# Eight gathers between the selectors of eight slots instead of four, and the combine that reads them four slots later

## The chip, the cores and the metric

One Trainium2 chip with 8 cores. Each core runs the same program on its own four of the 32 sequences, and the cores do not talk to each other. The metric is the time on the device in microseconds (us) of the slowest core; lower is better.

## The reference, cut to what matters

Four layers of attention and feed-forward, each with a residual and a layer norm. The change lies in the last one, a routed feed-forward with eight experts of which each token takes two:

```python
x = _layernorm(x + _L3_ffn_ref(x, ...), axis=-1)      # 32 x 256 tokens of 128, 1024 tokens per core

gout = x @ Wgate + bgate
topv, topi = jax.lax.top_k(gout, 2)
topw = jax.nn.softmax(topv, axis=-1)
combine = jnp.sum(jax.nn.one_hot(topi, 8) * topw[..., None], axis=-2)
x1 = x @ W1[e] + b1[e]; x2 = x @ W2[e] + b2[e]; z = x1 * x2          # for each expert e
g = z @ Wg[e] + bg[e]
o = g * jax.nn.sigmoid(g) * (z @ Wl[e] + bl[e])
y = o @ W3[e] + b3[e]
out = sum over e of combine[e] * y[e]
```

## The kernel before, in words

Every engine has its own hand-written instruction stream, and semaphores join them. In the last feed-forward (`ffn3` of TensorE, ScalarE and VectorE, `experts3` of GpSimd) a core takes its 1024 tokens in two halves of 512 (`STEPS` is 2, `TPI` is 4 tiles of 128 tokens in a half). GpSimd's `sort` scatters the two copies of each token's row to a table in HBM that is sorted by expert (`sorted3`), cut into 15 slots of 128 rows a half (`NS` is 15, `SLOTS` is 30). A slot belongs to one expert. All 30 slots run through one pipeline: TensorE does the first product (`first`, L1965 and L1967) of slot m, the gate product (`gate`, L1987 and L1991) of slot m-1 and the down product (`down`, L2011 and L2013) of slot m-2, with the transposes in between (`turn_slot` L1954, `turn_z` L1976, `turn_o` L2001). ScalarE takes the results out of PSUM (the silu is L1274, the result y is L1286), and VectorE multiplies (`product`, L2622; `gated`, L2633) and takes lower parts. The result of a slot goes to a table in HBM (`result3`) by SyncE's `keep_y` (L634).

GpSimd has two things to do in this pipeline. `select(n)` (L739) writes the one-hot row that picks the bias of slot n's expert; there are eight such buffers, so it waits for the down product of slot n-8 (`y_full` at n-7). The gathers (L729) fetch, for one tile t of 128 tokens and one of its two choices k, the 128 result rows of 512 bytes by an indirect DMA, whose descriptors GpSimd makes itself. The first gather of a half waits until all 15 results of the half are stored. VectorE's `combine(i)` (L2641, eight instructions) weights the gathered rows and adds them to the residual; it is put between the work of two slots for the first half and stands at the end for the second. What orders this work is only the order in which each stream is written: TensorE works through its queue in order, and so do VectorE and GpSimd.

The layer norm of both halves comes after the last slot, then the second half's gathers, its combine and its norm, and the stores.

Of the kernel before, what the change touches and what calls it, by code (L numbers as in the profile page):

```python
# [26 lines left out]
TPI = 4  # L27
# [45 lines left out]
NS = 2 * TOK // P + E3 - 1  # L73
# [6 lines left out]
def build(nc, d, out):  # L80
# [27 lines left out]
    def carve(region, *shape):  # L108

        n = int(np.prod(shape))  # L110
        base = place[region.name]
        assert base + n <= region.shape[1], (region.name, base + n)
        place[region.name] = base + n
        v = region[:, base:base + n]
        if len(shape) == 2:
            v = v.rearrange("p (a b) -> p a b", a=shape[0])
        if len(shape) == 3:
            v = v.rearrange("p (a b c) -> p a b c", a=shape[0], b=shape[1])
        return v
# [205 lines left out]
    yg3 = carve(mid, 2, TPI, P)  # L325
# [20 lines left out]
    index = small[:, 120:136].bitcast(U32).rearrange("p (i k t) -> p i k t", i=STEPS, k=2)  # L346
# [4 lines left out]
    result3 = [nc.dram_tensor(f"result{i}", (NS * P, P), F32, kind="Internal").ap() for i in range(STEPS)]  # L351
# [47 lines left out]
    def of(name, n):  # L399

        return sems["f3"][name], n + SHARED[name][2]
# [17 lines left out]
    def W(s, name, i, per, n):  # L419

        return s[name], (i + s["before"][name] if name in COMMON else i) * per + n

    def start(eng, l):

        if l != LAYERS[0]:
            eng.wait_ge(common["bn"], (sems[l]["steps before"] - 1) * TPI + 1)
# [65 lines left out]
    def kept(n, q):  # L492

        return len([m for m in range(n) if m % 4 == q])
# [157 lines left out]
    def _(pool):  # L652
# [24 lines left out]
        def inverse_std(s, i):  # L677

            pool.wait_ge(*W(s, "agg", i, TPI, TPI))
            pool.tensor_tensor(rstd[:, 0, :], mv[:, :, 1], epsc[:, :], op=ALU.add).then_inc(s["rstd_ready"], 1)  # L680
            pool.wait_ge(*W(s, "rstd_ready", i, 2, 1))
            pool.tensor_tensor(rstd[:, 1, :], rstd[:, 0, :], mhalf[:, :], op=ALU.pow).then_inc(s["rstd_ready"], 1)
# [26 lines left out]
        def sort(i, t):  # L709

            s = sems["f3"]
            if i == 0 and t == 0:
                pool.wait_ge(slots_zeroed, 16 * STEPS)
            pool.wait_ge(*of("index", i + 1))
            for k in range(2):
                pool.indirect_dma_start(sorted3[i][:, :], bass.IndirectOffsetOnAxis(index[:, i, k, t:t + 1], 0),
                                        xres[:, i * TPI + t, :], None).then_inc(s["sorted"], 16)

        def experts3():

            s = sems["f3"]
            def gather(i, t):
                if t == 0:
                    for q in range(4):
                        pool.wait_ge(s[f"y_stored{q}"], 16 * kept((i + 1) * NS, q))
                    if i:
                        pool.wait_ge(*of("summed", i * 2 * TPI))
                for k in range(2):
                    pool.indirect_dma_start(yg3[:, k, t, :], None, result3[i][:, :],  # L729
                                            bass.IndirectOffsetOnAxis(index[:, i, k, t:t + 1], 0)).then_inc(s[f"gathered{t // 2}"], 16)  # L730

            def select(n):
                i, k = divmod(n, NS)
                pool.wait_ge(*of("expert", i + 1))
                if n == 0:
                    pool.wait_ge(*W(sems["a3"], "t_full", STEPS - 1, 2, 1 + 2))
                if n >= 8:
                    pool.wait_ge(*of("y_full", n - 7))
                pool.tensor_scalar(sel3[:, n % 8, :], whose_all[i][:, k:k + 1].broadcast_to([P, P]), row_id, None,  # L739
                                   ALU.is_equal).then_inc(s["sel"], 1)  # L740

            for n in range(SLOTS):
                if NS > n >= 8 and n - 8 < TPI:
                    sort(1, n - 8)
                if NS + 7 <= n < NS + 7 + TPI:
                    gather(0, n - NS - 7)
                select(n)
            inverse_std(s, 0)
            for t in range(TPI):
                gather(1, t)  # L750
            inverse_std(s, 1)

        for l in LAYERS:
            s = sems[l]
# [22 lines left out]
            if l == "f3":  # L777
                for t in range(2, TPI):
                    sort(0, t)
                experts3()  # L780
                break
# [1267 lines left out]
    def _(dve):  # L2049
# [12 lines left out]
        n = [0]  # L2062
# [425 lines left out]
        def marks(i):  # L2488

            dve.wait_ge(*W(sems["f3"], "tanh", i, 1, 1))  # L2490
            place_link(dve.tensor_scalar(parts3[:, i, 0, :], rs[:, 5, :], 0.5, 0.5, ALU.mult, ALU.add))
            place_link(dve.tensor_scalar(parts3[:, i, 1, :], rs[:, 5, :], -0.5, 0.5, ALU.mult, ALU.add))
            dve.tensor_tensor(rt[:, 6, :, :], rt[:, 2, :, :], rt[:, 4, :, :], ALU.add).then_inc(sems["f3"]["hot"], 1)
# [114 lines left out]
        def ffn3():  # L2608
            s = sems["f3"]
            start(dve, "f3")  # L2610
            dve.wait_ge(w_loaded["f3"], NW["f3"])

            def slot_lower(n):
                dve.wait_ge(*of("x_upper", n + 1))
                dve.tensor_tensor(xr3[:, n % 2, 1, :], bank[4][:, 0:P], xr3[:, n % 2, 0, :].bitcast(F32),
                                  ALU.subtract).then_inc(s["x_lower"], 1)

            def product(n):
                dve.wait_ge(*of("t_done", n + 1))
                if n >= 2:  # L2620
                    dve.wait_ge(*of("zt_full", n - 1))
                dve.tensor_tensor(z3[:, n % 2, :], bank[n % 2][:, I3:2 * I3], t3[:, n % 2, :], ALU.mult).then_inc(s["z_done"], 1)  # L2622

            def z_lower(n):
                dve.wait_ge(*of("z_upper", n + 1))
                dve.tensor_tensor(zr3[:, n % 2, 1, :], bank[6][:, 0:I3], zr3[:, n % 2, 0, :].bitcast(F32),
                                  ALU.subtract).then_inc(s["z_lower"], 1)

            def gated(n):
                dve.wait_ge(*of("silu", n + 1))  # L2630
                if n >= 2:
                    dve.wait_ge(*of("ot_full", n - 1))
                dve.tensor_tensor(o3[:, n % 2, :], bank[2 + n % 2][:, I3:2 * I3], gs3[:, n % 2, :], ALU.mult).then_inc(s["o_done"], 1)  # L2633

            def combine(i):

                for h in range(2):
                    dve.wait_ge(s[f"gathered{h}"], (i + 1) * 16 * TPI)
                    for k in range(2):
                        for t in range(2 * h, 2 * h + 2):  # L2640
                            dve.scalar_tensor_tensor(out=r[:, t, :], in0=yg3[:, k, t, :], scalar=parts3[:, i, k, t:t + 1],  # L2641
                                                     in1=r[:, t, :] if k else xres[:, i * TPI + t, :], op0=ALU.mult, op1=ALU.add)\
                                .then_inc(s["summed"], 1)
                        dve.wait_ge(*of("summed", 2 * TPI * i + 2 * (2 * h + k + 1)))

            route(s, 1, bank[5], bgate3, 0)
            route(s, 1, bank[5], bgate3, 1)
            for n in range(2):
                slot_lower(n)
            for m in range(SLOTS + 2):  # L2650
                if m < SLOTS:
                    product(m)
                if m + 2 < SLOTS:
                    slot_lower(m + 2)
                if 1 <= m <= SLOTS:
                    gated(m - 1)
                if m == 1:
                    marks(1)
                if m < SLOTS:
                    z_lower(m)  # L2660
                if m == 4:
                    bases(1)
                if m == 5:
                    places(1)
                if m == 6:
                    experts(1)
                if m == NS + 8:
                    combine(0)
            layer_norm(s, 0)
            dve.wait_ge(*W(s, "x_done", 0, TPI, TPI))  # L2670
            combine(1)
            layer_norm(s, 1)
# [8 lines left out]
        ffn2()  # L2681
        attn3()
        ffn3()

    ctx.close()
# [87 lines left out]
```

## Time and profile before

| | |
|---|---|
| Time, median of 3 runs | 749.43 us (748.2 to 757.07) |
| The profiled execution, whole | 753.62 us |
| Its span, slowest core (core 7) | 751.6 us |
| Spans of the 8 cores | 737.0 to 751.6 us |
| TensorE, VectorE, ScalarE, GpSimd busy, core 7 | 82%, 58%, 50%, 38% |
| The 30 slots of the last feed-forward, core 7 | about 604 to 730 us |

The profiled execution is 4.2 us above the median of the runs, and 2.0 us of it lie outside the span of the slowest core. The stretch that the change touches is from 672 to 728 us on core 7: there the averages over the span say little, and what counts is how long a slot takes and which wait in it ends last.

### The profile page before, as it was taken

What the parts mean: (1) busy time and instruction counts of PE and PEld (TensorE: products, weight loads), DVE (VectorE), ACT (ScalarE), POOL (GpSimd) and SP (SyncE); (2) the same over time, 40 slices, a digit from 0 to 9 for tenths busy, and PEclk for the clock granted to TensorE, in tenths of its full rate; (3) what the DMA queues carried; (4) which work ended last, traced back from release to release, by engine and by line L of the source; (5) the groups of instructions that cost most, each with busy time, mean ns of one, the idle gap of its engine ahead of it and who ended that gap; (6) DMA issues with size and microseconds to landing.
All of it is one profiled execution on the core that took longest, in us unless ns stands there. A gap on an engine that the chain in (4) does not pass through costs nothing.

```text
span 751.6 us, 11214 instructions; the slowest of 8 cores (737.0 to 751.6 us)
## 1 busy us (share of the span) xinstructions
PE 619.8 (82%) x3718; PEld 445.1 (59%) x3718; DVE 438.8 (58%) x903; ACT 379.1 (50%) x704; POOL 282.5 (38%) x255
## 2 busy tenths in 40 slices
PE   4899979999799987776999999958585388998970
PEld 3566547877566533453677667536364277897860
DVE  4877745151678722258666666879889634333432
ACT  3577777362487662453565455657432034443430
POOL 4056641100000003334666367305886804315004
PEclk9899999999599886796999999969997579999995
DMA  2131410000000017000000000191000111111001
GB/s 65 44 104 30 113 29 1 1 0 1 1 3 2 3 42 204 0 1 0 1 1 0 1 1 1 56 314 32 1 5 0 47 39 39 55 39 43 19 24 54
DMA packets 36664, 26.60 MB, mean 35 GB/s; under 512 B 4801, under 2 KB 34802, under 8 KB 36610
## 3 DMA queue, kind: packets, MB, share of 16 engines
q1 hardware_dynamic: 35586, 23.79, 11.3%
q0 software_dynamic: 1024, 2.10, 0.9%
q8 instruction: 32, 0.52, 0.3%
q14 instruction: 22, 0.18, 0.1%
HBM read 20.25 MB, written 5.51 MB: 34 GB/s over the span
## 4 chain that ended last, share of the span: by engine, by line
PE 61%; DVE 14%; POOL 7%; ACT 6%; issue 6%; DMA 2%; another core or an unknown queue 2%; SPq 0%; POOLq 0%; DVEq 0%; ACTq 0%
PE banks L1503 10%; PE banks L1536 6%; PE banks L1991 5%; PE banks L1783 5%; PE banks L1360 5%; PE banks L1413 4%; PE banks L1372 3%; PE banks L1396 2%; PE banks L1967 2%; DVE neg_max L2150 2%; POOL early_r L707 2%; PE banks L2013 2%; ACT early L917 2%; POOL mid L833 2%
## 5 line engine op out<-in xcount | busy, mean ns | idle before, releaser
L2150 DVE TENSOR_REDUCE neg_max<-banks 128x4 f32<-128x1024 f32 x64 | 78.3, 1224 | 29.9 <-PE banks L1372 21.3
L819 POOL TENSOR_TENSOR early<-early 128x512 f32<-128x512 f32 (+1 forms) x48 | 71.4, 1511 | 53.1 <-DVE early L2407 30.8
L1503 PE MATMUL banks<-xTr,early_r 128*128 128x512 f32 (+1 forms) x304 | 80.4, 409 | 4.7 <-DVE early L2407 4.7
L1503 PEld LDWEIGHTS banks<-xTr,early_r 128*128 128x128 f32 (+1 forms) x304 | 54.9, 186 | 24.0 <-DVE early L2407 5.2
L917 ACT ACTIVATE early<-banks 128x1024 f32<-128x1024 f32 x64 | 64.9, 1014 | 5.5 <-PE banks L1396 5.0
L2414 DVE TENSOR_TENSOR early_r<-early,wg_upper 128x512 fp32r<-128x512 f32 (+2 forms) x52 | 44.1, 854 | 35.4 <-ACT wg_upper L1153 35.4
L1360 PE MATMUL banks<-xT,aug 128*128 128x256 f32 x192 | 57.0, 427 | 3.5 <-DVE early L2127 2.3
L1372 PE MATMUL banks<-k_p,q_p 64*128 64x256 f32 (+1 forms) x256 | 35.6, 359 | 13.3 <-DVE neg_max L2150 9.6
L688 POOL TENSOR_TENSOR rstd<-mv,epsc 128x2 f32<-128x2 f32 x8 | 1.7, 214 | 115.2 <-DVE mv L2179 115.2
L1360 PEld LDWEIGHTS banks<-xT,aug 128*128 128x128 f32 x192 | 36.6, 210 | 11.0 <-DVE early L2127 3.2
L1372 PEld LDWEIGHTS banks<-k_p,q_p 64*128 64x128 f32 (+1 forms) x256 | 21.7, 207 | 35.5 <-issue 16.3
L680 POOL TENSOR_TENSOR rstd<-mv,epsc 128x4 f32<-128x4 f32 x12 | 2.4, 199 | 105.3 <-DVE mv L2098 105.3
L1536 PE MATMUL banks<-early_r,w_upper 128*128 128x512 f32 x128 | 41.7, 400 | 0.1
L2633 DVE TENSOR_TENSOR mid<-banks,mid 128x256 f32<-128x256 f32 x30 | 12.7, 425 | 49.6 <-ACT mid L1274 40.1
L2407 DVE TENSOR_TENSOR early<-banks,early 128x512 f32<-128x512 f32 (+2 forms) x52 | 35.5, 683 | 4.5 <-PE banks L1503 4.5
L1144 ACT ACTIVATE early<-banks 128x512 f32<-128x512 f32 (+2 forms) x52 | 31.1, 598 | 12.5 <-PE banks L1503 10.6
L1876 PE MATMUL banks<-mid,ident 128*128 128x256 f32 x128 | 33.7, 423 | 4.4 <-ACT mid L1232 4.4
L1413 PE MATMUL banks<-early 128*32 128x256 f32 x512 | 37.2, 411 | 0.0
L1396 PE MATMUL banks<-q_p,k_p 64*128 64x256 f32 (+1 forms) x256 | 31.6, 326 | 4.6 <-ACT early L917 4.2
L1876 PEld LDWEIGHTS banks<-mid,ident 128*128 128x128 f32 x128 | 27.0, 214 | 11.8 <-ACT mid L1232 6.0
L1274 ACT ACTIVATE mid<-banks 128x256 f32<-128x256 f32 x30 | 11.5, 384 | 43.1 <-PE banks L1991 34.8
L1153 ACT CAST wg_upper<-early 128x512 fp32r<-128x512 f32 (+2 forms) x52 | 32.1, 618 | 1.9 <-POOL early L819 1.8
(302 smaller groups left out, 1612.6 us busy)
## 6 DMA issues: line engine op xcount, KB each, us to landing
early<-in_L_ffn_h_wT SPq DMA_DIRECT2D x8, 256.0 KB, 2.9
early<-in_L_ffn_W SPq DMA_DIRECT2D x2, 1024.0 KB, 8.9
early<-in_L_ffn_Wg SPq DMA_DIRECT2D x2, 1024.0 KB, 14.6
early<-in_L_ffn_Wl SPq DMA_DIRECT2D x2, 1024.0 KB, 12.7
sorted<-max SPq DMA_DIRECT2D x2, 960.0 KB, 6.9
aug<-sorted SPq DMA_DIRECT2D x6, 320.0 KB, 3.8
result<-mid SPq DMA_DIRECT2D x30, 64.0 KB, 1.5
mid<-in_L_ffn_Wg SPq DMA_DIRECT2D x1, 1408.0 KB, 9.4
```

The costliest lines, as they stand in the source:

```text
L819: pool.tensor_tensor(h, h, share2[0:n, j % 2, :], op=ALU.mult).then_inc(s["scaled"], 1)
L917: act.activation(pT[g % 2][:, 4 * pair:4 * pair + 4, :], banks[:, 0:2, :].rearrange("p b (k q) -> p (b k) q", k=2), ACT.Exp, scale=float(H ...
L1360: ins = pe.matmul(bk[:, j_ * S:(j_ + 1) * S], aug[:, j_, col, :], xT[:, o:o + S], start=True, stop=True)
L1372: ins = pe.matmul(bank[2 + m][:, q * S:(q + 1) * S], q_p[rows_, col, o + q * P:o + (q + 1) * P], k_p[rows_, col, o:o + S], start=True, sto ...
L1396: ins = pe.matmul(bank[m][:, half * S:(half + 1) * S], k_p[rows_, col, o + half * P:o + (half + 1) * P], q_p[rows_, col, o:o + S], start=T ...
L1413: ins = pe.matmul(bank[4][32 * hh:32 * hh + 32, 0:S], vh[:, b % 2 * 2 + k, HU * j + hh, :], pT[g % 2][:, 2 * hh + k, :], start=(k == 0), s ...
L1503: ins = pe.matmul(to, w[a], x[:, b, :], start=(k == 0), stop=(k == 2))
L1536: ins = pe.matmul(bank[c][:, :], w[a][:, k, c * P:(c + 1) * P], h[part][:, k, :], start=((part, k, a) == (0, 0, 0)), stop=((part, k) == OR ...
L1783: ins = pe.matmul(bank[4][:, :], w[a], h2r[x][b][0:n, c, :], start=(j == 0 and c == 0 and m == 0), stop=(j == E2 and c == 2 and m == 2))
L1876: ins = pe.matmul(bank[6 + u % 2][:, 0:S], ident[:, :], e3[u][:, h, :], start=(h == 0), stop=(h == HEADS3 - 1))
L2150: dve.tensor_reduce(neg_max[:, g % 2, :, 2 * pair:2 * pair + 2].rearrange("p q b -> p b q"), banks[:, 2:4, :].rearrange("p b (q n) -> p b ...
L2414: dve.tensor_tensor(h2r[1][b][0:n, c, :], h2[b][0:n, c, :], h2r[0][b][0:n, c, :].bitcast(F32), ALU.subtract)\
```

## The change

GpSimd's gathers of the first half, two between the selectors of four slots (n = 22 to 25), are put one between the selectors of eight slots (n = 22 to 29). VectorE's `combine(0)` goes from behind slot 23's `z_lower` to behind slot 27's. The second half's eight gathers are written differently and come in the same order.

```diff
-            def gather(i, t):
-                if t == 0:
+            def gather(i, t, k):
+                if t == 0 and k == 0:
                     for q in range(4):
                         pool.wait_ge(s[f"y_stored{q}"], 16 * kept((i + 1) * NS, q))
                     if i:
                         pool.wait_ge(*of("summed", i * 2 * TPI))
-                for k in range(2):
-                    pool.indirect_dma_start(yg3[:, k, t, :], None, result3[i][:, :],
-                                            bass.IndirectOffsetOnAxis(index[:, i, k, t:t + 1], 0)).then_inc(s[f"gathered{t // 2}"], 16)
+                pool.indirect_dma_start(yg3[:, k, t, :], None, result3[i][:, :],
+                                        bass.IndirectOffsetOnAxis(index[:, i, k, t:t + 1], 0)).then_inc(s[f"gathered{t // 2}"], 16)
...
-                if NS + 7 <= n < NS + 7 + TPI:
-                    gather(0, n - NS - 7)
+                if NS + 7 <= n < NS + 7 + 2 * TPI:
+                    gather(0, (n - NS - 7) // 2, (n - NS - 7) % 2)
                 select(n)
             inverse_std(s, 0)
             for t in range(TPI):
-                gather(1, t)
+                for k in range(2):
+                    gather(1, t, k)
             inverse_std(s, 1)
...
-                if m == NS + 8:
+                if m == NS + 12:
                     combine(0)
```

On GpSimd, in the second half's slots, the streams of before and of now stand against each other like this (`L739` of before and `L738` of now are the selectors, `L729` and `L728` the gathers; `mid<-result` is the gathered buffer from the result table). First before:

```order
L739 TENSOR_SCALAR mid_r<-aw 128x128 x11
L729 DMA mid<-result,aw 128x128 x2
L739 TENSOR_SCALAR mid_r<-aw 128x128
L729 DMA mid<-result,aw 128x128 x2
L739 TENSOR_SCALAR mid_r<-aw 128x128
L729 DMA mid<-result,aw 128x128 x2
L739 TENSOR_SCALAR mid_r<-aw 128x128
L729 DMA mid<-result,aw 128x128 x2
L739 TENSOR_SCALAR mid_r<-aw 128x128 x5
```

The same place on GpSimd with the change, from the same selector on (the pattern of the last two rows goes on to the eighth gather and the thirtieth selector):

```order
L738 TENSOR_SCALAR mid_r<-aw 128x128 x11
L728 DMA mid<-result,aw 128x128
L738 TENSOR_SCALAR mid_r<-aw 128x128
L728 DMA mid<-result,aw 128x128
L738 TENSOR_SCALAR mid_r<-aw 128x128
L728 DMA mid<-result,aw 128x128
L738 TENSOR_SCALAR mid_r<-aw 128x128
```

No two gathers of the first half stand next to each other any more, and the last four are behind selectors that were the last five in a row.

On VectorE the combine (the four rows L2641) now follows the `z_lower` (L2626) of slot 27, with the `product` (L2622) of slots 28 and 29 still to come:

```order
 L2626 TENSOR_TENSOR mid_r<-banks,mid_r 128x256
 L2641 SCALAR_TENSOR_TENSOR r<-mid,aw,xres 128x128 x2
 L2641 SCALAR_TENSOR_TENSOR r<-mid,aw,r 128x128 x2
 L2641 SCALAR_TENSOR_TENSOR r<-mid,aw,xres 128x128 x2
 L2641 SCALAR_TENSOR_TENSOR r<-mid,aw,r 128x128 x2
-L2622 TENSOR_TENSOR mid<-banks,mid 128x256
-L2615 TENSOR_TENSOR mid_r<-banks,mid_r 128x128
```

The two rows with a minus are slot 24's product and the lower part of slot 26's rows, which stood right behind the combine before and now come ahead of it, with those of three slots more. TensorE, ScalarE and SyncE have the same streams as before.

## Rows read from the trace of the kernel before

**Rows 1.** Cores of the profiled execution: span, mean granted TensorE clock.

```profile
core 0: 742.0 us, clock 0.907
core 1: 742.8 us, clock 0.909
...
core 5: 747.4 us, clock 0.898
...
core 7: 751.6 us, clock 0.897
```

**Rows 2.** Timeline, ScalarE, core 7: silu of slots 16 to 19; start, us, idle before.

```profile
674.88 0.38 ACT L1274 ACTIVATE mid<-banks 128x256 f32<-128x256 f32 x1 [1.16 <-PE banks L1991]
680.03 0.38 ACT L1274 ACTIVATE mid<-banks 128x256 f32<-128x256 f32 x1 [2.62 <-PE banks L1991]
686.28 0.38 ACT L1274 ACTIVATE mid<-banks 128x256 f32<-128x256 f32 x1 [2.75 <-remote]
689.95 0.38 ACT L1274 ACTIVATE mid<-banks 128x256 f32<-128x256 f32 x1 [1.28 <-PE banks L1991]
```

**Rows 3.** The same on core 1.

```profile
673.93 0.38 ACT L1274 ACTIVATE mid<-banks 128x256 f32<-128x256 f32 x1 [1.17 <-PE banks L1991]
...
684.99 0.38 ACT L1274 ACTIVATE mid<-banks 128x256 f32<-128x256 f32 x1 [1.16 <-PE banks L1991]
```

**Rows 4.** The same on core 5.

```profile
674.77 0.38 ACT L1274 ACTIVATE mid<-banks 128x256 f32<-128x256 f32 x1 [1.16 <-PE banks L1991]
...
689.50 0.38 ACT L1274 ACTIVATE mid<-banks 128x256 f32<-128x256 f32 x1 [1.17 <-PE banks L1991]
```

**Rows 5.** Timeline, GpSimd, core 7: selectors and gathers.

```profile
668.41 0.60 POOL L739 TENSOR_SCALAR mid_r<-aw 128x128 fp32r<-128x128 f32 x1 [3.10 <-PE banks L2013]
674.67 1.07 POOL L729 DMA_INDIRECT mid<-result,aw  x1 [5.66 <-DMA result<-mid]
676.01 0.94 POOL L729 DMA_INDIRECT mid<-result,aw  x1 [0.27 <-issue]
677.00 0.62 POOL L739 TENSOR_SCALAR mid_r<-aw 128x128 fp32r<-128x128 f32 x1
677.79 1.03 POOL L729 DMA_INDIRECT mid<-result,aw  x1 [0.17 <-issue]
679.09 0.95 POOL L729 DMA_INDIRECT mid<-result,aw  x1 [0.27 <-issue]
...
685.24 0.95 POOL L729 DMA_INDIRECT mid<-result,aw  x1 [0.27 <-issue]
...
702.10 0.60 POOL L739 TENSOR_SCALAR mid_r<-aw 128x128 fp32r<-128x128 f32 x1 [3.09 <-PE banks L2013]
```

**Rows 6.** Chain of waits of core 7 in order of time: start, us, what.

```profile
680.68 0.87 another core or an unknown queue
...
683.18 3.08 another core or an unknown queue
```

**Rows 7.** Timeline, ScalarE, core 7, while the second half is sorted.

```profile
635.62 0.38 ACT L1274 ACTIVATE mid<-banks 128x256 f32<-128x256 f32 x1 [2.77 <-remote]
641.88 0.38 ACT L1274 ACTIVATE mid<-banks 128x256 f32<-128x256 f32 x1 [2.77 <-remote]
```

**Rows 8.** GpSimd's scatters, core 7: duration ns min/median/max, first and last start us.

```profile
L716 POOL DMA_INDIRECT sorted<-xres,aw x16: 954/999/3054, 581.8 to 640.2; - x16
```

**Rows 9.** Timeline, VectorE, core 7: the combine, slot 24's product.

```profile
701.95 0.41 DVE L2626 TENSOR_TENSOR mid_r<-banks,mid_r 128x256 fp32r<-128x256 f32 x1
702.28 0.60 DVE L2641 SCALAR_TENSOR_TENSOR r<-mid,aw,xres 128x128 f32<-128x128 f32 x2
...
704.87 0.42 DVE L2622 TENSOR_TENSOR mid<-banks,mid 128x256 f32<-128x256 f32 x1
```

**Rows 10.** Timeline, TensorE, core 7: slot 24's transposes.

```profile
705.35 0.44 PE L1976 MATMUL banks<-ident,mid 128*128 128x128 f32 x2 [0.49 <-DVE mid L2622]
```

**Rows 11.** Timeline, ScalarE, core 7: the silus of slots 23 and 24.

```profile
704.89 0.39 ACT L1274 ACTIVATE mid<-banks 128x256 f32<-128x256 f32 x1 [1.17 <-PE banks L1991]
709.37 0.38 ACT L1274 ACTIVATE mid<-banks 128x256 f32<-128x256 f32 x1 [1.16 <-PE banks L1991]
```

**Rows 12.** Timeline, VectorE, core 7: slot 27's lower part, slot 28's product.

```profile
717.51 0.42 DVE L2626 TENSOR_TENSOR mid_r<-banks,mid_r 128x256 fp32r<-128x256 f32 x1
718.87 0.42 DVE L2622 TENSOR_TENSOR mid<-banks,mid 128x256 f32<-128x256 f32 x1 [0.94 <-ACT mid L1262]
```

**Rows 13.** Timeline, TensorE, core 7: slot 28's transposes.

```profile
720.15 0.38 PE L1976 MATMUL banks<-ident,mid 128*128 128x128 f32 x2
```

**Rows 14.** DMA issues of core 0: median us from issue to landing.

```profile
mid<-result,aw POOLq DMA_INDIRECT x16, 2.6
```

## The prediction

> **What bounds the kernel now.** I read the cores first. Core 7 sets the time with 751.6 us; core 5 stands at 747.4, core 0 at 742.0 and core 1 at 742.8 [rows 1]. All run the same program, so there is something on cores 7 and 5 that the others don't have, and a change that touches the slowest core alone can move the metric by what separates it from the next.
>
> Next come the slots, by ScalarE's silu, of which there is one a slot. On core 1 three slots take 684.99 - 673.93 = 11.06 us, 3.69 a slot, and each silu waits 1.16 to 1.17 us for the gate matmuls just ahead of it [rows 3]. TensorE has no idle time there: it sets the pace, and ScalarE, VectorE and GpSimd wait for it. On core 7 three slots take 689.95 - 674.88 = 15.07 us, which is 4.01 us more than core 1 needs, and the silus wait 2.62 and 2.75 us, the second for a releaser that the profile can't name [rows 2]. On core 5 they take 689.50 - 674.77 = 14.73, 3.67 us more [rows 4]. The chain of waits of core 7 shows the same as 0.87 and 3.08 us under "another core or an unknown queue" [rows 6].
>
> Then what else runs at that time. GpSimd's gathers start at 674.67 and the last begins at 685.24 [rows 5]: the slow slots are those of the gathers. The first pair (674.67 and 676.01) lies beside a silu on time; the second (677.79, 679.09) lies beside the silu that comes at 680.03, and the last (until 685.24 + 0.95 = 686.19) beside that of 686.28. The same happens when GpSimd scatters rows for the second half, with silus that wait 2.77 us twice [rows 7, 8]. So on two of eight cores a run of back-to-back indirect DMAs goes with late wake-ups of ScalarE. Slots without such DMAs are at 3.69 again on core 7 too.
>
> Last, the combine. Its first row starts at 702.28, slot 24's product behind it at 704.87 instead of right after the lower part, and TensorE's transposes of that product wait 0.49 us at 705.35 [rows 9, 10]. The next silu comes 709.37 - 704.89 = 4.48 us after the one before [rows 11].
>
> **The selectors.** Nothing is added: eight gathers before, eight after, by 0.94 to 1.07 us each [rows 5]. They begin at the same time, as the first waits for the store of slot 14 in both (5.66 us of idle GpSimd, [rows 5]). From there I write GpSimd's new order with 1.05 us a gather, 0.60 a selector and 0.2 between. Selector n must wait for slot n-8; selector 21 came at 668.41, so 22 is due at 672.1, 23 at 675.8, 24 at 679.5, 25 at 683.2, and so on by 3.69. That gives gathers at 674.7, 676.7, 678.7 and 680.6 (spacing 2.0, where pairs had 1.55 on average), then at 683.9, 687.7, 691.4 and 695.1, one a slot (estimates from rows 5). Behind the first wait stand selectors 22 to 29. Selector 29 came at 702.10 before [rows 5], 16 us ahead even of slot 28's product and transposes [rows 12, 13]. With the new order it would come at about 698 where no slot is late. No selector becomes late, and TensorE never waits for one: cost zero. If that cover were gone, a late selector would cost 1.2 us of gather each.
>
> **The landing.** A gather lands 2.6 us after its issue [rows 14], so the last is there at about 698. The combine of before would begin at 702.28, or some 4 us earlier without the late slots: it would just have been in time. At slot 27 it begins when `z_lower(27)` is done, 717.51 + 0.42 = 717.93 in the trace of before [rows 12], minus what slots 23 to 27 gain. The wait in `combine(0)` costs nothing in either place. SyncE's stores and the second half's gathers stay where they are, as these wait for slot 29's store.
>
> **The combine.** The cost at slot 24, before: VectorE is busy from 702.28 to 704.87, 2.59 us; in slot 28, where nothing stands between, the product starts 718.87 - 717.51 = 1.36 us after the lower part [rows 12], which at slot 24 would be 701.95 + 1.36 = 703.31, so it is 1.56 us late. Of this TensorE feels 0.49 as idle time, and the slot is longer by 4.48 - 3.69 = 0.79 us [rows 11]. The cost at slot 28, now: `z_lower(27)` ends at 717.93, the combine would end at 720.5, the product of slot 28 that began at 718.87 would end at 720.9 instead of 719.29, and its transposes, at 720.15 in before [rows 13], would start at about 721.0: 0.85 us. Bounds: 0.7, if the tail takes some of it back, to 1.1 us, if the missing `turn_slot` leaves TensorE more idle time. I take 0.9, so +0.1 us net, range -0.1 to +0.3.
>
> **The late slots.** This is the term that matters, and the trace of before doesn't show gathers one at a time, so I bound it. Upper bound of the gain: the whole 4.01 us of core 7; core 5 then loses 3.67 as well, so core 7 still ends last, at 747.6. Lower bound: they remain in full, or each gather now makes its own slot late. The nearest rows for the latter are the slots of core 7 beside pairs, (5.15 - 3.69) = 1.46 and (6.25 - 3.69) = 2.56 us; half a pair by the smaller is 0.73 us, and eight times that is 5.8, 1.8 more than now. What speaks for a gain is that a silu may be late by some 0.8 us before TensorE feels it: the combine's 1.56 us of delay cost only 0.79. A lateness of 2.62 - 1.16 = 1.46 us by two gathers exceeds this reserve, one of 0.73 by one gather doesn't. What speaks against is the spacing of the first four, 2.0 us against 1.55, hardly thinner. I take it that these four keep their half and the last four lose theirs: -2.0 us.
>
> The sum on the profiled execution is 753.62 - 2.0 + 0.1 = 751.7. The median of the runs is 749.43, 4.2 lower; I carry the same -1.9 us over: **747.5 us**.
>
> The Trainium skill has a rule that speaks against this term. SBUF — State Buffer, section "SBUF: two separate sides", says that engine lanes and DMA ports can't contend with each other, and that TensorE and ScalarE never wait on anyone's port. By it a gather couldn't delay a silu, and spreading gathers would give nothing. This case's trace has silus that come 1.46 and 1.59 us later than usual beside gathers, but not on six of the cores, so it doesn't decide the cause.
>
> **The rivals.**
> *Nothing changes* (0.33). The late wake-ups come from something that the DMAs as such don't set, and move to other slots or keep their total; or they are as large as this in the profiled execution alone. For it: cores 0 to 3 issue the same pairs and have no late slot; the profiled execution is 4.2 us longer than the median. Against it: the late silus of core 7 in this feed-forward all lie beside indirect DMAs [rows 2, 7]. Time: 749.43 + 0.1 = 749.5.
> *All of it goes* (0.14). One gather at a time never exceeds the reserve. Then 749.43 - 4.0 + 0.1 = 745.5. Against it: the four at 2.0 us spacing.
> *Each gather makes a slot late* (0.13), the other side. The lateness goes per gather and isn't hidden: TensorE's in-order queue meets eight late slots in place of two. It decides from 0.5 us a slot upwards (8 x 0.5 = 4.0, today's sum); at 0.73 it is 5.8, or +1.8 us, and with the combine's +0.3 the time is 751.5.
> That the change doesn't do what it says can be left out: both streams show it.
>
> **How the numbers follow.** The forecast has 0.40, with a range of its own of 746.3 to 748.6 (a quarter to three quarters of the 4.01 us gone, and the combine's bounds). The 8-in-10 range takes in "nothing changes" with half a microsecond to each side for the spread of the medians, and "all of it goes" nearly: 745.3 to 751.3. It leaves out most of the last rival. A measurement of this kernel can tell about 2%, 15 us, from no change, and all cases lie within 5: within 2% 0.98, faster 0.01, slower 0.01.
>
> **What the changed profile would show.** Right: gathers at about 2.0 us spacing, then one a slot, all landed by about 700; selectors at 3.69; ScalarE's waits for silus beside the last four gathers at 1.16 to 1.9 us on every core; three slow slots reduced to one or two; the one longer slot moved from 24 to 28, at 4.4 to 4.6 us. Wrong: silus of 2.7 us waits beside single gathers, or slow slots away from any gather; a VectorE wait for gathered rows at the combine; a selector that TensorE waits for; more than 1.1 us at slot 28.

## The result

| | |
|---|---|
| Time with the change, median of 20 runs | 747.63 us (744.06 to 801.38) |
| Time before, median of 20 runs | 750.75 us (747.07 to 806.76) |
| Ratio | 0.9952, 95% interval 0.9931 to 0.9974 |
| Spans by core, profiled execution | 733.3 to 745.0 us |

The kernel became 0.48% faster, 3.6 us of 750.75, clear of noise and under 2%. Runs of over 760 us occur with and without the change, and the ratio leaves them out. The forecast was 747.5, a gain of 1.9 us on the 749.43 of three runs; the measured gain is nearly twice that. The time agrees so well by luck: the 20 runs of the kernel before have a median 1.3 us higher than the three that the forecast started from, and this made up for the term that was too small.

Of the profile after, core 3 is the slowest. The rows are ScalarE's silus of slots 16 to 19, beside the gathers, as in [rows 2]:

```profile
672.38 0.38 ACT L1274 ACTIVATE mid<-banks 128x256 f32<-128x256 f32 x1 [1.16 <-PE banks L1991]
676.07 0.38 ACT L1274 ACTIVATE mid<-banks 128x256 f32<-128x256 f32 x1 [1.16 <-PE banks L1991]
679.76 0.38 ACT L1274 ACTIVATE mid<-banks 128x256 f32<-128x256 f32 x1 [1.16 <-PE banks L1991]
683.44 0.38 ACT L1274 ACTIVATE mid<-banks 128x256 f32<-128x256 f32 x1 [1.16 <-PE banks L1991]
```

Every slot takes 3.69 us and every silu waits 1.16 us. This holds on all eight cores: no slot from 15 to 22 is above 3.70 us anywhere. The gathers on GpSimd, which answer to [rows 5]:

```profile
672.19 1.07 POOL L728 DMA_INDIRECT mid<-result,aw  x1 [5.66 <-DMA result<-mid]
673.29 0.63 POOL L738 TENSOR_SCALAR mid_r<-aw 128x128 fp32r<-128x128 f32 x1
674.08 1.03 POOL L728 DMA_INDIRECT mid<-result,aw  x1 [0.17 <-issue]
675.14 0.63 POOL L738 TENSOR_SCALAR mid_r<-aw 128x128 fp32r<-128x128 f32 x1
675.94 1.03 POOL L728 DMA_INDIRECT mid<-result,aw  x1 [0.17 <-issue]
677.01 0.62 POOL L738 TENSOR_SCALAR mid_r<-aw 128x128 fp32r<-128x128 f32 x1
677.80 1.03 POOL L728 DMA_INDIRECT mid<-result,aw  x1 [0.17 <-issue]
680.67 0.61 POOL L738 TENSOR_SCALAR mid_r<-aw 128x128 fp32r<-128x128 f32 x1 [1.84 <-PE banks L2013]
...
692.51 1.03 POOL L728 DMA_INDIRECT mid<-result,aw  x1 [0.17 <-issue]
```

The first four come 1.87 us apart, the last four one a slot, the eighth at 692.51: the order that was forecast. The combine, on VectorE and then as TensorE feels it, answers to [rows 9, 10]:

```profile
710.01 0.41 DVE L2626 TENSOR_TENSOR mid_r<-banks,mid_r 128x256 fp32r<-128x256 f32 x1
710.34 0.60 DVE L2641 SCALAR_TENSOR_TENSOR r<-mid,aw,xres 128x128 f32<-128x128 f32 x2
...
712.92 0.42 DVE L2622 TENSOR_TENSOR mid<-banks,mid 128x256 f32<-128x256 f32 x1
```
```profile
713.40 0.44 PE L1976 MATMUL banks<-ident,mid 128*128 128x128 f32 x2 [0.60 <-DVE mid L2622]
```

The long step between silus is now that from 27 to 28. The silus, which answer to [rows 11]:

```profile
709.25 0.38 ACT L1274 ACTIVATE mid<-banks 128x256 f32<-128x256 f32 x1 [1.17 <-PE banks L1991]
712.84 0.38 ACT L1274 ACTIVATE mid<-banks 128x256 f32<-128x256 f32 x1 [1.23 <-PE banks L1991]
717.26 0.38 ACT L1274 ACTIVATE mid<-banks 128x256 f32<-128x256 f32 x1 [1.24 <-PE banks L1991]
```

It is 4.42 us where that slot took 3.58 to 3.60 before: about 0.83 us more, against 4.48 - 3.69 = 0.79 (0.83 on most cores) in the old place. Moving the combine cost nothing.

What the change didn't touch is still there: the scatters of the second half stand in pairs, and the silus beside them are late, as in [rows 7].

```profile
628.34 0.38 ACT L1274 ACTIVATE mid<-banks 128x256 f32<-128x256 f32 x1 [1.16 <-PE banks L1991]
633.27 0.38 ACT L1274 ACTIVATE mid<-banks 128x256 f32<-128x256 f32 x1 [2.40 <-PE banks L1991]
639.41 0.38 ACT L1274 ACTIVATE mid<-banks 128x256 f32<-128x256 f32 x1 [1.96 <-remote]
```

4.93 and 6.14 us in place of 3.69. This alone doesn't make core 3 the slowest: core 1 loses 4.1 us beside the scatters, core 3 3.4. But core 1 had its first silu of the last feed-forward at 602.6 us, core 3 at 609.5, so core 3 still ends last.

### The profile page after: what moved, and what is told of

It is laid out like the page before. It is cut to its first block, busy times and chain, and to the rows that moved or that the text cites. A ratio compares the mean times of both kernels' runs of the same rounds, so it can differ in the third digit from the quotient of the medians.

```text
span 745.0 us, 11214 instructions; the slowest of 8 cores (733.3 to 745.0 us)
## 1 busy us (share of the span) xinstructions
PE 615.5 (83%) x3718; PEld 444.0 (60%) x3718; DVE 438.3 (59%) x903; ACT 379.1 (51%) x704; POOL 283.1 (38%) x255
## 4 chain that ended last, share of the span: by engine, by line
PE 62%; DVE 15%; POOL 7%; issue 6%; ACT 5%; DMA 3%; SPq 1%; another core or an unknown queue 1%; POOLq 0%; DVEq 0%; ACTq 0%
PE banks L1503 10%; PE banks L1536 6%; PE banks L1991 6%; PE banks L1783 5%; PE banks L1360 5%; PE banks L1413 4%; PE banks L1372 3%; PE banks L1396 3%; PE banks L1967 3%; DVE neg_max L2150 2%; POOL early_r L707 2%; PE banks L2013 2%; ACT early L917 2%; POOL mid L833 2%; DVE max L2551 1%
## 5 line engine op out<-in xcount | busy, mean ns | idle before, releaser
L1360 PEld LDWEIGHTS banks<-xT,aug 128*128 128x128 f32 x192 | 36.6, 210 | 10.1 <-DVE early L2127 2.2
L1876 PE MATMUL banks<-mid,ident 128*128 128x256 f32 x128 | 32.2, 409 | 4.4 <-ACT mid L1232 4.4
L1991 PE MATMUL banks<-wg_upper,mid_r 128*128 x120 | 32.5, 282 | 0.0
```

The lines of the kernel that those rows point to most:

```text
L1360: ins = pe.matmul(bk[:, j_ * S:(j_ + 1) * S], aug[:, j_, col, :], xT[:, o:o + S], start=True, stop=True)
L1876: ins = pe.matmul(bank[6 + u % 2][:, 0:S], ident[:, :], e3[u][:, h, :], start=(h == 0), stop=(h == HEADS3 - 1))
L1991: ins = pe.matmul(bank[2 + n % 2][:, g * I3:(g + 1) * I3], zr3[:, n % 2, a, f * P:(f + 1) * P], w[b][f][:, bass.ds(e, 1), :].rearrange("p ...
```

## The experiments

The measure in all of them is the **excess**: what the slots beside the gathers (silus 15 to 22) or beside the scatters (silus 3 to 13) take above 3.69 us each, read from consecutive silus on each core. On the kernel before it was 4.2 and 3.7 us beside the gathers on cores 7 and 5, 0.5 and 0.65 on cores 4 and 6, and 0 on the others. Beside the scatters it was 4.3 us on core 7 and 2.0 on core 5.

The excess can have two parts. One is waiting: an engine takes up a finished result late. The other is TensorE's clock: on core 5 the matmuls that follow the late slot ran at half the clock (granted clock 0.50, which is 1.2 of 2.4 GHz, from 683.5 to 686.5 us), after TensorE had been idle for 1.88 us. On core 7 it stayed at 1.00 after idle stretches of 1.74 and 1.81 us. The chain of core 5 has the twelve gate matmuls of a slot at that clock and those of the next slot at full clock:

```profile
682.78 2.09 PE banks L1991 x12
688.04 1.42 PE banks L1991 x12
```

With the other matmuls of that stretch the half clock costs about 1.6 of core 5's 3.7 us (an estimate from such pairs of rows; these two give 0.67). Core 7's 4.2 us are waiting alone.

**The change again, and each of its parts alone.**

> The changed kernel once more, as the yardstick for the others on this chip. Theory A (late wake-ups come from indirect DMAs issued in pairs): ratio to before 0.995, no silu in slots 16 to 24 more than 1.3 us behind its gate matmuls on any core, late slots left only where the second half is sorted. Theory B (late slots fall on cores and places by chance): in this execution some cores have late slots beside the gathers. Slot 28 is 4.42 us long.

Ratio 0.9948 (0.9913 to 0.9984). No excess beside the gathers on any core; beside the scatters 4.1 us on core 5, 1.3 on core 7, 0.5 and 0.35 on cores 4 and 6. One profile is one execution, but the spans of all runs say the same. In the 28 shortest of the 31 runs of the kernel before that were taken beside this one, core 5 or core 7 is the longest 26 times, with 748.9 and 746.5 us on average, where the other six have 739.9 to 741.7. In the 8 shortest of the 12 runs with the change these two are down to 743.6 and 742.6. So the late slots aren't thrown about by chance (theory B).

```diff
-                if m == NS + 8:
+                if m == NS + 12:
                     combine(0)
```

> Only the combine moves, the gathers stay in pairs. Both theories: the long slot moves from 24 (4.5 us) to 28 (4.42 us), net 0.0 us. Theory A: late slots beside the gather pairs on one to three cores, 3 to 4 us in sum on each, ratio to before 1.000. If the combine's place were the gain, the ratio would be 0.995.

Ratio 0.9991 (0.9955 to 1.0027), the excess is there: 3.9 us on core 5, 3.0 on core 7, 0.65 and 0.5 on cores 4 and 6. Core 5's silus, of which the one at 684.06 ends a slot of 6.96 us:

```profile
677.10 0.39 ACT L1274 ACTIVATE mid<-banks 128x256 f32<-128x256 f32 x1 [1.89 <-PE banks L1991]
684.06 0.38 ACT L1274 ACTIVATE mid<-banks 128x256 f32<-128x256 f32 x1 [2.71 <-remote]
```

The other part alone keeps the new gathers and leaves the combine at `NS + 8`.

> The change without its second part: gathers one at a time, combine still at slot 23. By the trace of before the last gather lands 0.5 us or so ahead of the combine, so VectorE waits at most 1 us for it; slot 24 takes 4.5 us (5.0 if the gather is late), slot 28 3.6. No late slots beside the gathers. Ratio as for the change, 0.995.

Ratio 0.9932 (0.9907 to 0.9956), excess 0 on all cores, slot 24 at 4.51 to 4.53 us. VectorE goes from the lower part straight into the combine, without waiting for rows (core 5):

```profile
693.42 0.41 DVE L2626 TENSOR_TENSOR mid_r<-banks,mid_r 128x256 fp32r<-128x256 f32 x1
693.76 0.60 DVE L2641 SCALAR_TENSOR_TENSOR r<-mid,aw,xres 128x128 f32<-128x128 f32 x2
```

The eighth gather starts at 690.67 on this core, and with 2.6 us to its landing [rows 14] it is there at about 693.3 (an estimate), half a microsecond ahead of the combine. The gathers are the whole gain; the combine's move wasn't even needed to make room for them.

**How close, how many.**

```diff
-                if NS + 7 <= n < NS + 7 + TPI:
-                    gather(0, n - NS - 7)
+                if NS + 7 <= n < NS + 7 + 2 * TPI and (n - NS - 7) % 2 == 0:
+                    gather(0, (n - NS - 7) // 2)
...
-                if m == NS + 8:
+                if m == NS + 12:
                     combine(0)
```

> The gathers as pairs again, one pair at every second selector, so the number per time is that of the change. Combine at slot 27. Theory A1 (what counts is that two stand back to back): late slots of 1 to 2.5 us come back beside some pairs on one to three cores, ratio to before about 0.999. Theory A2 (what counts is how many fall in some 6 us): none, ratio 0.995 as for the change.

Ratio 0.9937 (0.9911 to 0.9963). Excess 0.75 us on core 7, 0.55 on core 4, 0.2 on cores 5 and 6. That is less than the 1 to 2.5 us of theory A1 and more than the none of A2, and the ratio is the one of A2. On core 7 a pair starts at 685.17 and the silu beside it is 0.40 us late:

```profile
683.51 0.39 ACT L1274 ACTIVATE mid<-banks 128x256 f32<-128x256 f32 x1 [1.16 <-PE banks L1991]
687.60 0.38 ACT L1274 ACTIVATE mid<-banks 128x256 f32<-128x256 f32 x1 [1.57 <-PE banks L1991]
```

Here the pairs start 3.7 to 8 us apart, in the kernel before 3.1 us: a pair does a little harm where the next leaves it time, and much where it follows at once. In this execution the scatters cost core 7 7.3 us, and its span is 749.5.

```diff
-                if NS + 7 <= n < NS + 7 + TPI:
-                    gather(0, n - NS - 7)
+                if n == NS + 7:
+                    for t in range(TPI):
+                        gather(0, t)
...
-                if m == NS + 8:
+                if m == NS + 12:
                     combine(0)
```

> All eight gathers of the first half in one run ahead of selector 22, combine at slot 27. Theory A (the length of a run of indirect DMAs and how close they follow each other sets the lateness): late slots 16 to 18 on at least as many cores as with pairs and 4 us or more in sum on the worst of them; ratio to before 1.000 to 1.006. Theory B (by chance, whatever the order): the same 0 to 4 us as before, ratio 1.000. GpSimd is at the gathers for 10 us, and selector 22 is still 5 slots early, so a late selector is not expected.

Ratio 1.0068 (1.004 to 1.0096), slower. Excess 8.9, 9.9, 7.8 and 9.6 us on cores 4 to 7, none on 0 to 3. Core 7's gathers run from 671.89 to 681.46, 1.2 us apart, and the silu that was due at 675.8 comes when they are over:

```profile
672.08 0.38 ACT L1275 ACTIVATE mid<-banks 128x256 f32<-128x256 f32 x1 [1.17 <-PE banks L1992]
681.48 0.38 ACT L1275 ACTIVATE mid<-banks 128x256 f32<-128x256 f32 x1 [6.88 <-remote]
688.26 0.39 ACT L1275 ACTIVATE mid<-banks 128x256 f32<-128x256 f32 x1 [2.61 <-PE banks L1992]
```

The gate matmuls of that silu had ended long before, at 675.73 by this row of TensorE:

```profile
675.45 0.28 PE L1992 MATMUL banks<-k,mid_r 128*128 x1
```

The third row of ScalarE is late for the other reason. TensorE was idle for 6.93 us, and from 684 to 688 us its granted clock was 0.50, as it was on cores 4, 5 and 6 for 6.5 to 10 us beside and behind their gathers. In the chain of core 7 the same twelve gate matmuls take, ahead of the gathers' stall and behind it:

```profile
670.62 1.42 PE banks L1992 x12
685.66 2.56 PE banks L1992 x12
```

With the slot's other matmuls this makes about 2.4 of core 7's 9.6 us (an estimate from such rows); the rest is waiting. The ratio of 1.0068 is a little above the range of theory A.

> The run of eight gathers again, each for the first 64 tokens of its tile alone (the other 64 rows are not fetched, so half of the tokens of the first half are combined with whatever stands in the buffer). If the lateness goes by descriptors and rows, slots 16 to 18 are late by about half of the 8 to 10 us that the full run cost (4 to 5 us), or less if a gather also takes GpSimd less time; if it goes by the number of GpSimd DMA instructions in a row, 8 to 10 us as with all rows. Ratio to before 0.998 for the first, 1.007 for the second.

```diff
-                    pool.indirect_dma_start(yg3[:, k, t, :], None, result3[i][:, :],
-                                            bass.IndirectOffsetOnAxis(index[:, i, k, t:t + 1], 0)).then_inc(s[f"gathered{t // 2}"], 16)
+                    rows_ = P if i else 64
+                    pool.indirect_dma_start(yg3[0:rows_, k, t, :], None, result3[i][:, :],
+                                            bass.IndirectOffsetOnAxis(index[0:rows_, i, k, t:t + 1], 0)).then_inc(s[f"gathered{t // 2}"], 16)
...
```

The rest of this edit is the same as in the run before: eight gathers ahead of selector 22, combine at slot 27.

Median 757.63 us, beside 752.93 before; four runs, which give no ratio. Excess 9.1, 9.8, 8.5 and 9.4 us on cores 4 to 7, as much as with all rows and again with a granted clock of 0.50 behind the stall. A gather took 0.91 us instead of 0.94, and they start 1.17 us apart. Half the rows and half the bytes change nothing.

```diff
+                    if filler:
+                        pool.tensor_tensor(scratch[:, 2 * t + k, :], epsc[:, 0:2], mhalf[:, 0:2], op=ALU.pow)
...
+                if n == NS + 7:
+                    for t in range(TPI):
+                        gather(0, t, True)
...
```

> The run of eight gathers with a small power operation of GpSimd (0.69 us) behind each, so that they come 2.0 us apart instead of 1.2, and no two stand together, but eight come in a row without a selector's wait. If an operation of GpSimd between two gathers is what keeps slots on time, no slot is late and the ratio is 0.995. If the number within some microseconds counts, four at this spacing cost nothing in the change, and eight give 0 to 3 us of late slots on one or two cores, ratio 0.995 to 1.000.

Ratio 0.996 (0.9926 to 0.9994). All eight gathers in a row, 1.95 us apart, and no silu beside them late. But every core has 0.70 to 0.75 us of excess, all in one slot. It is another wait, which the expectation had not foreseen: selector 22 comes only after the last gather, at 687.30 on core 6, and the first product of slot 22 stands still until it is there:

```profile
687.30 3.50 POOL L742 TENSOR_SCALAR mid_r<-aw 128x128 fp32r<-128x128 f32 x6
```
```profile
688.01 0.47 PE L1969 MATMUL banks<-xTr,mid_r 128*128 128x512 f32 x1 [0.55 <-issue]
```

That is the rival of a late selector, which the change itself avoids.

**Whose DMAs.**

```diff
...
+            if n == NS:
+                for q in range(4):
+                    sp.wait_ge(s[f"y_stored{q}"], 16 * kept(NS, q))
+                for t in range(TPI):
+                    for k in range(2):
+                        sp.dma_start(yg3[:, k, t, :], result3[0][(2 * t + k) * P:(2 * t + k + 1) * P, :]).then_inc(plain[t // 2], 16)
...
-                if NS + 7 <= n < NS + 7 + TPI:
-                    gather(0, n - NS - 7)
                 select(n)
...
-                    dve.wait_ge(s[f"gathered{h}"], (i + 1) * 16 * TPI)
+                    dve.wait_ge(s[f"gathered{h}"] if i else plain[h], 16 * TPI)
```

> GpSimd's eight gathers of the first half are left out; SyncE issues eight plain DMAs of the same 64 KB each (consecutive rows, not the tokens' rows, so the sum is of other rows) back to back at the same place, combine at slot 23. If late slots come from data and landings of eight 64 KB transfers in a row, they stay at 3 to 4 us on one or two cores. If they come from GpSimd's making descriptors, or its instructions, close together, slots 16 to 20 are all at 3.69 us on every core and the ratio is 0.995 to before.

Ratio 0.9954 (0.9917 to 0.999). Excess 0 on all cores. Core 5's queue and its silus at that time:

```profile
681.91 3.62 SPq L645 DMA_DIRECT2D mid<-result  x8
```
```profile
680.34 0.38 ACT L1279 ACTIVATE mid<-banks 128x256 f32<-128x256 f32 x1 [1.16 <-PE banks L1996]
684.03 0.38 ACT L1279 ACTIVATE mid<-banks 128x256 f32<-128x256 f32 x1 [1.16 <-PE banks L1996]
687.72 0.38 ACT L1279 ACTIVATE mid<-banks 128x256 f32<-128x256 f32 x1 [1.16 <-PE banks L1996]
```

Eight transfers of the same size within 3.6 us, denser than any run of gathers, and no silu is late. So it is not the data, nor how many DMAs land. These copies read rows that lie one behind the other; that the scattered rows of the gathers aren't the cause either rests on the runs with 64 rows and with the filler. The scatters, still GpSimd's and in pairs, cost 10.1 and 10.6 us on cores 4 and 5 in this same execution, again with TensorE at half the clock for part of it.

**The same for the scatters, and a better kernel.**

These two edits are against the changed kernel. The first also lets `sort` take one choice k at a time:

```diff
-            for k in range(2):
+            for k in ks:
...
-                if NS > n >= 8 and n - 8 < TPI:
-                    sort(1, n - 8)
+                if 8 <= n < 8 + 2 * TPI:
+                    sort(1, (n - 8) // 2, ((n - 8) % 2,))
```

> The changed kernel with the eight scatters of the second half also put one between the selectors of eight slots (8 to 15), not two between four. Theory A: the late slots 5 to 7 (3.4 to 4.1 us on the slowest cores) go as those of the gathers went, ratio to the changed kernel 0.995, to before 0.990 (743 us against 750.7). Theory B: no change, 0.995 to before.

Ratio 0.9925 (0.9894 to 0.9957), median 745.25, its 8 runs from 743.25 to 747.79. No excess in either place: one step on core 7 is 3.87 us, all others are on time. The late slots beside the scatters are gone, but the ratio is short of the expected 0.990, which its interval just takes in. The interval also overlaps that of the changed kernel (0.9913 to 0.9984), so how much time this gains beyond the change isn't settled. Eight scatters follow each other at 1.9 us here, so even a long run at this distance harms nothing (core 1):

```profile
628.17 1.05 POOL L716 DMA_INDIRECT sorted<-xres,aw  x1 [27.60 <-DVE aw L2514]
629.27 0.62 POOL L738 TENSOR_SCALAR mid_r<-aw 128x128 fp32r<-128x128 f32 x1
630.06 1.05 POOL L716 DMA_INDIRECT sorted<-xres,aw  x1 [0.17 <-issue]
...
641.43 1.05 POOL L716 DMA_INDIRECT sorted<-xres,aw  x1 [0.18 <-issue]
```

The second has the single scatters as well, and cuts the combine in two:

```diff
-                if m == NS + 12:
-                    combine(0)
+                if m in (NS + 11, NS + 12):
+                    combine(0, (m - NS - 11,))
```

> Gathers and scatters one at a time, and the combine cut into its two halves, one behind slot 26's lower part and one behind slot 27's. Each half takes 1.3 us of VectorE, of which 0.94 fit into its idle time ahead of the next product, so each product is 0.36 us late, within what a slot tolerates: slots 27 and 28 at 3.6 to 3.7 us in place of 3.6 and 4.42, 0.8 us less than with scatters and gathers alone. Ratio to before 0.991. If the halves' waits and order cost as much as they save, it equals the version without them, 0.9925.

Ratio 0.9894 (0.9868 to 0.992), median 744.07: the lowest time of the study, 8 us below before. The intervals of this run and the last just overlap; that the cut combine costs nothing is shown by the trace, where the step from silu 27 to 28 is 3.58 or 3.59 us on all cores, in place of 4.42. The half combine is hidden: it ends at 705.06, the product behind it starts at 705.10, and the silus around it are 3.69 and 3.59 us apart (core 3).

```profile
703.81 0.60 DVE L2641 SCALAR_TENSOR_TENSOR r<-mid,aw,xres 128x128 f32<-128x128 f32 x2
704.45 0.61 DVE L2641 SCALAR_TENSOR_TENSOR r<-mid,aw,r 128x128 f32<-128x128 f32 x2
705.10 0.42 DVE L2622 TENSOR_TENSOR mid<-banks,mid 128x256 f32<-128x256 f32 x1
```
```profile
702.72 0.38 ACT L1274 ACTIVATE mid<-banks 128x256 f32<-128x256 f32 x1 [1.16 <-PE banks L1991]
706.41 0.38 ACT L1274 ACTIVATE mid<-banks 128x256 f32<-128x256 f32 x1 [1.17 <-PE banks L1991]
710.00 0.38 ACT L1274 ACTIVATE mid<-banks 128x256 f32<-128x256 f32 x1 [1.24 <-PE banks L1991]
```

## Why the prediction was right, and which term was too small

- **What bounds the kernel: right.** Late slots beside GpSimd's indirect DMAs on a few cores, which set the slowest core. The plain DMAs, the filled run and the change's two parts alone show that the gathers cause them, where the prediction had only that they coincide. Two readings were off: cores 4 and 6 had late slots too (0.5 and 0.65 us), not cores 5 and 7 alone, and of core 5's 3.67 us about 1.6 were TensorE at half the clock, not lateness of ScalarE.
- **The selectors: right.** Gathers 1.87 us apart, then one a slot; no selector is late. What a late one can cost was seen with the filled run: 0.73 us.
- **The landing: right.** No wait in the combine, also with the old place.
- **The combine: within its range, but not worth its 0.1 us.** The estimate for the new place was 0.9, measured 0.83, which is what the old place cost.
- **The late slots: mis-sized.** The term was -2.0 us with the step that the first four gathers, at 2.0 us spacing, would keep their half. They kept nothing: 0 us of excess on eight cores in each of the five profiles that have this order. The spacing of 2.0 is not "hardly thinner" than 1.55. The average of 1.55 hid that the two of a pair start 1.3 us apart; with starts 1.2 to 1.35 us apart lateness builds up, with 1.9 it doesn't, not even with eight in a row. "All of it goes" was the right case for this term, and its -4.0 + 0.1 lies next to the measured -3.6.
- **The rivals.** "Nothing changes" falls: the ratio's interval ends at 0.9974, and the late slots are gone. "Each gather makes a slot late" falls as well: single gathers cost 0 us. The reserve argument, that 0.8 us are hidden in each slot, isn't what saved the single gathers: their silus are not late at all.
- **The page.** SBUF — State Buffer, section "SBUF: two separate sides", of the Trainium skill, has engine lanes and DMA ports apart, so that neither can slow the other. For plain DMAs the runs agree (excess 0). For indirect DMAs that GpSimd issues back to back, silus of ScalarE came up to 5.7 us later than usual (6.88 against 1.17) in the run of eight on core 7. The runs don't show a port as the path; they do show that spreading the gathers gives time, and here the measurement decides.

Open: by what path GpSimd's closely spaced indirect DMAs hold up the other engines. What the rows show is late hand-overs: TensorE's results were finished and ScalarE took them up late, while VectorE and TensorE then waited for ScalarE, and GpSimd went on with its gathers. The profile names no releaser. Open too is whether the time between two starts counts or that another GpSimd instruction stands between them: every run with 1.9 us had one, none with 1.2 to 1.35 us did. The excess hits the cores of one die (cores 4 to 7 in nine of the profiles with an excess, 0 to 3 in one, the profile after), and the same cores again and again: beside the experiments' first four runs it was cores 5 and 7, and in the 20 runs of the result with the change core 1 is the longest 13 times. Why these cores wasn't tested.

## What to carry to other kernels

Put something else of GpSimd's between two of its indirect DMAs: at 1.9 us from start to start eight of them cost nothing, at 1.2 us the slots beside them took 8 to 10 us longer on half of the cores, about 2.4 of it (core 7) because TensorE came out of the stall at half its clock. Look at all cores, not at the slowest: a loss that some of the eight cores have, in slots that the others run on time, may be a stall that can be removed, and what runs beside it in time says what to test first. A block of work on an engine with idle gaps between dependent steps goes free when it is cut to the size of the reserve: 2.6 us cost 0.83, twice 1.3 us cost nothing.

## What the runs showed of the hardware

- The excess beside GpSimd's indirect DMAs depends on how close they follow each other, not on their rows: eight at 1.2 us cost 7.8 to 9.9 us with 128 rows and 8.5 to 9.8 with 64; four pairs 3.0 to 4.2 on the two worst cores; pairs that start 3.7 to 8 us apart up to 0.75; singles at 1.9 us 0. In each profile it falls on the cores of one die.
- After such a stall TensorE's granted clock can be at 0.50: twelve gate matmuls took 2.56 us instead of 1.42 after 6.93 us of idle time (eight gathers in a run, core 7), and 2.09 in part at that clock after 1.88 us (before, core 5).
- Eight plain 64 KB DMAs of SyncE within 3.6 us cost 0.
- In a run, an indirect DMA of 64 rows occupies GpSimd for 0.91 us, one of 128 rows for 0.94: 64 rows more cost 0.03 us.
